# Rearranging the start of an eight-core CIN tower kernel: W2 loaded later by SyncE, half of the first tile's field loads issued from ScalarE's queue, and one h2 quarter copied by VectorE

**Profile.** One profiled execution on the slowest core, in us unless ns is written; L12 is line 12 of the kernel. 1 busy time (PEld: TensorE's weight loads), 2 busy tenths in 40 slices (PEclk: granted clock), 3 DMA queues, 4 the chain that ended last, 5 costly groups with the idle time before them and its releaser, 6 DMA issues.

```text
span 376.4 us, 4946 instructions; the slowest of 8 cores (367.1 to 376.4 us)
## 1 busy us (share of the span) xinstructions
PE 323.0 (86%) x1201; PEld 216.7 (58%) x1201; DVE 284.8 (76%) x299; ACT 243.6 (65%) x368; POOL 259.9 (69%) x181
## 2 busy tenths in 40 slices
PE   0065198897499999999999999999999999699997
PEld 0043085654266665666665666666665567459686
DVE  0321298893699979998999898989998997887610
ACT  0620647952599469947985797689759973974821
POOL 4776057888099969997999799767865575555410
PEclk9985569999699999999999999999999999999996
DMA  6765599389939957874686749463923140000000
GB/s 183 207 114 102 134 182 199 45 221 176 192 42 183 218 91 172 178 146 81 141 175 118 136 79 209 83 165 72 215 47 105 51 90 2 0 1 3 0 0 2
DMA packets 22945, 42.89 MB, mean 114 GB/s; under 512 B 15445, under 2 KB 17710, under 8 KB 20818
## 3 DMA queue, kind: packets, MB, share of 16 engines
q1 hardware_dynamic: 17622, 38.33, 47.5%
q0 software_dynamic: 2560, 0.66, 3.5%
q10 hardware_dynamic: 2735, 3.58, 3.5%
...
## 4 chain that ended last, share of the span: by engine, by line
PE 61%; DMA 13%; ACT 9%; issue 7%; SPq 7%; DVE 2%; ACTq 0%; POOL 0%; DVEq 0%; POOLq 0%
PE bank L660 25%; PE bank L649 22%; PE bank L637 11%; DMA x_rows<-embedding_rows 6%; ACT bank L780 5%; DMA x_pairs<-x_rows 4%; ACT z_hi_pool L759 3%; SPq L456 3%; DMA embedding_rows<-in_tables,table_row 2%; SPq L462 2%; PE bank L696 2%; DVE z_pool L569 1%; SPq L450 1%; PE bank L683 1%; DMA ids_and_starts<-in_ids_and_starts 1%
## 5 line engine op out<-in xcount | busy, mean ns | idle before, releaser
L371 POOL TENSOR_TENSOR z_lo_pool<-z_pool,z_hi_pool 128x1024 fp32r<-128x1024 f32 (+4 forms) x96 | 182.1, 1904 | 68.4 <-ACT z_hi_pool L759 59.0
L660 PE MATMUL bank<-z_full,w_full 128*128 128x512 f32 (+6 forms) x318 | 134.0, 558 | 0.0
L759 ACT ACTIVATE z_hi_pool<-z_pool 128x1024 fp32r<-128x1024 f32 (+4 forms) x98 | 82.6, 859 | 55.9 <-DVE z_pool L569 53.7
L780 ACT ACTIVATE bank<-bank,b 32x512 f32<-32x512 f32 (+1 forms) x144 | 85.9, 597 | 35.7 <-remote 17.8
L569 DVE TENSOR_TENSOR z_pool<-x_wide,bank 128x1024 f32<-128x1024 f32 (+2 forms) x90 | 83.7, 954 | 18.9 <-ACT bank L780 18.8
L408 POOL DMA_INDIRECT embedding_rows<-in_tables,table_row x80 | 77.2, 965 | 29.7 <-DVE z_lo_pool L371 14.0
L660 PEld LDWEIGHTS bank<-z_full,w_full 128*128 128x128 f32 (+3 forms) x318 | 61.1, 194 | 46.4 <-issue 41.4
L649 PE MATMUL bank<-z_hi_pool,w_hi 128*128 128x512 f32 (+5 forms) x169 | 71.1, 425 | 8.1 <-ACT z_hi_pool L759 7.6
L569 DVE TENSOR_TENSOR z_full<-x_wide,bank 128x1536 f32<-128x1536 f32 (+5 forms) x45 | 70.7, 1570 | 0.7 <-PE bank L660 0.6
L649 PE MATMUL bank<-z_hi_pool,w_lo 128*128 128x512 f32 (+5 forms) x169 | 62.3, 373 | 0.0
L637 PE MATMUL bank<-z_lo_pool,w_hi 128*128 128x512 f32 (+5 forms) x169 | 60.9, 429 | 0.3 <-POOL z_lo_pool L371 0.3
...
## 6 DMA issues: line engine op xcount, KB each, us to landing
...
embedding_rows<-in_tables,table_row POOLq DMA_INDIRECT x80
...
```

The lines of the kernel that those rows point to most:

```text
L371: eng.tensor_tensor(lo[r], z_of(kind, n)[r, m, cols], hi[r].bitcast(F32), ALU.subtract).then_inc(lo_made[kind], 1)
L660: ins = nc.tensor.matmul(acc[:, cols], w_of, z_full[r, n % FULL_RING, c - c0, cols], start=(c == 0), stop=(final and c == c1 - 1))
L759: nc.scalar.activation(z_hi[kind][r, n % HI_RING[kind], m, 0:COLS[j]], z_of(kind, n)[r, m, 0:COLS[j]], ACT.Copy).then_inc(hi_made[kind], 1)
L780: nc.scalar.activation(h[q * QUARTER:(q + 1) * QUARTER, cols], acc[src, cols], ACT.Relu, bias=bias[src, :]).then_inc(done, 1)
```

**Old kernel.**

- device time, median of 3 runs: 378.77 us (375.97 to 379.69)
- span of the profiled execution, slowest core (core 1): 376.4 us
- spans of the eight cores in it: 367.1 to 376.4 us
- median of the runs less that span: 2.4 us
- PE / DVE / ACT / POOL busy on core 1: 323.0 / 284.8 / 243.6 / 259.9 us
- moved by DMA on core 1: 42.89 MB

**Reference program.**

```python
# e: (2048, 39, 16), gathered from 39 embedding tables, one row each per sample and field
h = e
for i in range(3):                                  # Wr: (39, Fk, 128); Fk = 39, 64, 64
    out = relu(einsum('bfd,bgd,fgs->bsd', e, h, Wr) + b[:, None])
    if i != 2:
        h, direct = out[:, :64], out[:, 64:]
    else:
        direct = out
    outs.append(direct)
z = concatenate(outs, axis=1).sum(axis=-1)          # (2048, 256)
h = relu([z, dense] @ W_top1 + b_top1)              # 272 -> 512
h = relu(h @ W_top2 + b_top2)                       # 512 -> 256
y = h @ W_top3
```

**Change tried.**

1. **W1 and W2 arrive sorted.** On the host, the chunks that are split into hi and lo come first. The others (7 of 20 in W1, 8 of 20 in W2) are loaded straight into `w_full`, with no ACT copy. The split ones are rounded and subtracted in two pieces per layer.
2. **W2 later.** ACT's queue no longer loads W2; SP issues its two parts after the store of tile 1 and ahead of tile 1's wrap. ACT rounds W2's two pieces after the roundings of L1(0), and POOL, not DVE, makes the two `w_lo` pieces, ahead of its first L0(1) unit.
3. **SP stores and wraps tile 1** (before: ACT), between the wide loads of tile 0 and the base of tile 1.
4. **ACT's queue issues half of tile 0's loads**: the second pairs (3 DMAs) and quarters 2 and 3 of the three wide parts (6 DMAs). SP keeps the base, the first pairs and quarters 0 and 1.
5. **POOL gathers half of tile 2 ahead** (5 of 10), the other 5 one by one after its first units of tile 0.
6. **Top weights later**: `load_top` after tile 4's wrap instead of tile 2's.
7. **h2's last quarter by VectorE**: ACT writes h2_A in 3 steps, DVE copies quarter 0 to quarter 3 within PSUM. FINISHES_AT_ONCE goes from 5 to 4.
8. The three biases come in one DMA.

```diff
-FINISHES_AT_ONCE = QUARTERS + 1
-LATE_FINISH = ((("h2", 5),), (("h2", 6),), (("h2", 7),), (("h2", 8), ("h1", 0)),
+A_COPIES = (QUARTERS, QUARTERS - 1)
+FINISHES_AT_ONCE = QUARTERS
+LATE_FINISH = ((("h2", 4),), (("h2", 5),), (("h2", 6),), (("h2", 7), ("h1", 0)),
-FINISHES = 2 * QUARTERS + 1
+FINISHES = (2 * QUARTERS + 1, 2 * QUARTERS)
+HI_PIECES = {1: ((0, 5), (5, SPLIT_CHUNKS[1])), 2: ((0, SPLIT_CHUNKS[2] // 2), (SPLIT_CHUNKS[2] // 2, SPLIT_CHUNKS[2]))}
+EARLY_OF_TILE2 = GATHERS[2] // 2
...
+        def wide_weights_hi(eng, layer, piece):
+            slots = slice(*HI_PIECES[layer][piece])
+            eng.activation(w_hi[layer][:, slots, :], w_raw[layer][:, slots, :], ACT.Copy).then_inc(w_hi_made[layer], 1)
+        def wide_weights_lo(eng, layer, piece):
+            slots = slice(*HI_PIECES[layer][piece])
+            eng.wait_ge(w_hi_made[layer], piece + 1)
+            eng.tensor_tensor(w_lo[layer][:, slots, :], w_raw[layer][:, slots, :],
+                              w_hi[layer][:, slots, :].bitcast(F32), ALU.subtract).then_inc(w_lo_made[layer], 1)
+        def load_split_weights(eng, layer):
+            eng.dma_start(w_raw[layer][:, :, :], t[f"W{layer}"][:, 0:SPLIT_CHUNKS[layer] * P].rearrange(
+                "r (c s) -> r c s", s=P)).then_inc(w_loaded[layer], 16)
+        def load_plain_weights(eng, layer):
+            eng.dma_start(w_full[layer][:, :, :], t[f"W{layer}"][:, SPLIT_CHUNKS[layer] * P:CHUNKS[layer] * P].rearrange(
+                "r (c s) -> r c s", s=P)).then_inc(w_full_loaded[layer], 16)
...
 # GpSimd
-            for j in range(AHEAD):
-                gather(j, range(GATHERS[j]))
+            gather(0, range(GATHERS[0]))
+            gather(1, range(GATHERS[1]))
+            gather(2, range(EARLY_OF_TILE2))
...
+                late = list(range(EARLY_OF_TILE2, GATHERS[2])) if j == 0 else []
                 for i, (layer, u) in enumerate(los):
+                    if j == 0 and (layer, u) == (0, split_units(0)[0]):
+                        for piece in range(len(HI_PIECES[2])):
+                            wide_weights_lo(pool, 2, piece)
...
+                    if late:
+                        gather(2, [late.pop(0)])
...
 # SyncE
             store_fields(0)
-            wait_stored(0)
+            sp.wait_ge(x_stored[0], 16 * STORES[0])
             load_base(0)
-            load_pairs(0)
+            load_pairs(sp, 0, (0,))
             for part, (t0, t1) in enumerate(FIRST_WIDE):
-                load_wide(0, t0, t1, first_wide_loaded[part])
+                load_wide(sp, 0, t0, t1, first_wide_loaded[part], (0, 1))
+            store_fields(1)
+            load_split_weights(sp, 2)
+            load_plain_weights(sp, 2)
+            wait_stored(1)
+            wrap_rows(sp, 1)
             for j in range(LAST):
                 wait_z_made(sp, j, 0)
-                if j == 0:
-                    wait_stored(1)
                 load_base(j + 1)
                 sp.wait_ge(x_wrapped, 16 * (j + 1))
...
-                if j == 0:
+                if j == 2:
                     wait_weights(sp, (1, 2))
                     load_top()
...
 # VectorE, ahead of products(j, 2); these wait for steps 0 to 2 and for h2_copied
+                dve.wait_ge(out1, FINISHES[1] * j + 1)
+                h2 = h_bank[h_place(j, H2_A)]
+                nc.vector.tensor_copy(h2[(QUARTERS - 1) * QUARTER:P, 0:COLS[j]], h2[0:QUARTER, 0:COLS[j]]
+                                      ).then_inc(h2_copied, 1)
...
 # ScalarE
-            for l in (1, 2):
-                act.dma_start(w_raw[l][:, :, :], t[f"W{l}"].rearrange("r (c s) -> r c s", s=P)).then_inc(w_loaded[l], 16)
-            for b, src in ((b0, t["b0"]), (b1, t["b1"]), (b2, t["b2"])):
-                act.dma_start(b[:, :], src.rearrange("(p o) -> p o", o=1)).then_inc(biases_loaded, 16)
+            load_split_weights(act, 1)
+            load_plain_weights(act, 1)
+            act.dma_start(biases[:, :], t["biases"]).then_inc(biases_loaded, 16)
             act.wait_ge(w0_added, 1)
             for u, _, _ in units(0):
-                weight_hi(0, u)
+                first_weight_hi(u)
+            act.wait_ge(w_loaded[1], 16)
+            wide_weights_hi(nc.scalar, 1, 0)
             for part in wrap_parts(0):
                 wait_first_gathers(act, part)
                 store_part(act, 0, part).then_inc(x_stored[0], 16)
-            act.wait_ge(w_loaded[1], 16)
-            for u, _, _ in units(1):
-                weight_hi(1, u)
-            act.wait_ge(w_loaded[2], 16)
-            for u in W2_FIRST_UNITS:
-                weight_hi(2, u)
-            act.wait_ge(biases_loaded, 16 * 3)
+            wide_weights_hi(nc.scalar, 1, 1)
+            act.wait_ge(x_stored[0], 16 * STORES[0])
+            load_pairs(act, 0, (1,))
             copy_x(0)
-            act.wait_ge(gathered[1], 16 * GATHERS[1])
-            for part in store_parts(1):
-                store_part(act, 1, part).then_inc(x_stored[1], 16)
-            act.wait_ge(x_stored[1], 16 * STORES[1])
-            wrap_rows(act, 1)
-            for step in range(FINISHES):
+            for part, (t0, t1) in enumerate(FIRST_WIDE):
+                load_wide(act, 0, t0, t1, first_wide_loaded[part], (2, 3))
+            act.wait_ge(biases_loaded, 16)
+            for step in range(FINISHES[0]):
                 finish(0, 0, step)
...
+                if j == 0:
+                    act.wait_ge(w_loaded[2], 16)
+                    for piece in range(len(HI_PIECES[2])):
+                        wide_weights_hi(nc.scalar, 2, piece)
```

More of the change, by code:

```diff
@@ L160, with split_chunks_first @@
 FIRST_WIDE = list(zip([0] + FIRST_ENDS[:-1], FIRST_ENDS))
-W2_FIRST_UNITS = [u for u, _, c1 in units(2) if 2 * c1 <= WIDE_CHUNKS + 2]
+HI_PIECES = {1: ((0, 5), (5, SPLIT_CHUNKS[1])), 2: ((0, SPLIT_CHUNKS[2] // 2), (SPLIT_CHUNKS[2] // 2, SPLIT_CHUNKS[2]))}
+def split_chunks_first(layer):
+    plain = [c for u, c0, c1 in units(layer) for c in range(c0, c1) if kind_of(layer, u) == "full"]
+    return [c for c in range(CHUNKS[layer]) if c not in plain] + plain
 assert all(X_SLOTS in (c1 for _, _, c1 in units(l)) for l in (1, 2))
@@ L765, in finish @@
                 cols = slice(0, COLS[j])
[L766 removed]
+                copies_a = A_COPIES[layer]
+                if step == copies_a + QUARTERS:
                     if j >= 2:
```

128 lines of the change are left out of this document (62 added, 66 removed).

**Predicted.** Bound: arrival of fields before own(2), PE's pace after it. On core 1, -11.75 us to own(2) and -3.3 in the steady part give 361.4; with 0.6 for the slowest core and 2.4 to the median, 364.4 us, range 359.5 to 372.

**Outcome.** Change in run time: -3.0%.

| | before | after |
|---|---|---|
| device time, median | 378.77 us (375.97 to 381.32, 5 runs) | 367.33 us (365.12 to 369.05, 5 runs) |
| ratio, 95% interval | | 0.9697 [0.9634, 0.9759] |
| span of the profiled execution, slowest core | 376.4 us | 363.6 us |
| spans of the eight cores | 367.1 to 376.4 us | 360.5 to 363.6 us |

The account below looks back on a forecast made before the run.

Parts of the forecast that it names:

- What bounds the kernel: Whole kernel: after own(2) it runs at PE's pace, before it at the pace at which fields arrive.
- Part 5: Top weights away from tile 2: its pairs come 9.1 us sooner, more than the 7.7 us waited; own(2) at 84.8.
- Part 6: h2's last quarter on DVE: a copy of 0.65 us closes PE's 0.48 us gap per tile, worth 3.3 us.
- Part 1: First 20 us: without W2's 1280 KB ahead, tile 0's rows arrive 3 us sooner (bounds 0 and 4.4).
- Part 2: Tile 0's loads from two queues: layer 0's finish at 30 to 31 us, 1.5 us of it from second pairs.
- Part 3: Tile 1's chain of store, W2, wrap and pairs: pairs issued at 36 us (bounds 33.5 and 42), own(1) at 52.
- W2 before the wrap: Sign of being wrong, at the start: tile 1's pairs issued at 40 us or later.
- Part 4: POOL's W2 low parts (3.6 us) and five late gathers (about 1 us each): hidden but for 1.5 us (bounds 0 and 5).
- The sum: Core 1: own(2) -11.75 and steady part -3.3 us give 361.4, slowest core 362, run median 364.4.
- The fields come no sooner: Rival on the start: tile 1's pairs stay at 42, own(1) at 57.5, own(2) at 88.8; 367.8 us, chance 0.24.
- The rival of the slower side: POOL holds tile 2's late gathers past about 62 us, pairs a queue's length later: 381.9 us; slower by over 1%, chance 0.05.
- DVE did not become the bound: Rival on steady tiles: DVE's copy comes on top, a tile takes 37.2 us; about 372.6 us, chance 0.09.

Follow-up runs that it names:

- a3_h2_by_act: The changed kernel with the h2 copy undone, so ScalarE writes all four quarters again: 371.01 us, ratio 0.9823 to the kernel before.
- b5: The changed kernel with W2 loaded by ScalarE's queue right behind W1, ahead of the first gathers: 365.93 us, ratio 0.9660 to the kernel before.
- b2: The changed kernel with W2's two loads on ScalarE's queue behind its wide rows of tile 0: 366.23 us, ratio 0.9623 to the kernel before.
- b6: The changed kernel with W2 loaded behind tile 1's pairs, its roundings and low parts behind those of L0(1): 366.67 us, ratio 0.9685 to before.
- c0: The kernel before with only the later top weights and VectorE's copy of h2's last quarter: 369.13 us, ratio 0.9691 to the kernel before.

**Why the prediction came out as it did, by its steps.**

**What bounds the kernel.** Right: from own(2) on the kernel runs at PE's pace, and own(2) on the slowest core set the old time. One reading was off: the 0.96 us of waiting that the text gives to own(1) of core 1 belongs to tile 2's first pairs, and own(1) waited 0.29. The sum of 31.3 us uses it in the right place.

**Part 5, the top weights: right.** Alone, 8.6 us were measured (interval 6.3 to 10.8), 7.7 taken in the rival's sum. The wait of own(2) fell to 0 to 1.7 us on all cores, and no wide rows became late.

**Part 6, the copy: right in mechanism, 3.3 us perhaps too little.** A copy takes 0.70 us (0.65 taken). Measured by time, the part is worth 3.9 us alone, with an interval of 2.5 to 5.2 that includes 3.3, and 4.8 us in the changed kernel. A steady tile became 0.63 us shorter, but not every tile did: from own(2) to own(8) core 1 went from 217.8 to 215.0 us, 0.48 us for each of six tiles, just as taken. What was taken too small is the end: 0.45 us, where own(8) to the end took 62.0 to 65.5 us before and 60.1 to 63.5 after (62.3 to 64.5 in a3_h2_by_act). How much of that is the clock is open.

**Part 1: right in the trace, not seen in own(1).** Tile 0's base is issued at 15.8 to 17.1 us, the 3 us sooner that were said (18.5 to 19.8 before), but b5 beside b2 shows own(1) no later when this is undone.

**Part 2: the 1.5 us of the second queue are zero.** Layer 0's finish starts at 30.35 us with two queues and at 30.54 with one on core 4; it was forecast at 30 to 31 and lies at 30.4 to 34.3 over the cores. The Trainium skill, "DMA: Bandwidth & Descriptors", section "Issuing engines are not separate DMA queues", says that issuing from several engines saves only the time to issue; the two traces agree.

**Part 3, the step that failed: tile 1's pairs issued at 36 and own(1) at 52 on the slowest core.** They were issued at 38.4 to 40.8, and own(1) was at 56.4 on core 4. I had put W2 in front of the wrap with 4.4 us, at the 288 GB/s of the first loads, issued at 29.5 and landed at 34, and the wrap landed at 35.5. In the trace W2 takes 7.4 to 9.3 us from issue to landing: on core 4 it is issued at 31.35 while tile 1's store is still under way, the engines move 45 to 56 GB/s until 34 us and 197 to 282 GB/s after it, and W2 lands at 40.60. The wrap landed 3 to 5 us later than forecast, and b2 and b6 show W2 as the cause: with it out of the way, about 2 us instead of 6.8 on core 4. I had named this as the sign of being wrong, "W2 before the wrap".

**Part 4, the second step that was mis-sized: POOL "hidden but for 1.5 us".** PE waits 3.2 to 7.6 us for POOL's low parts, 0.2 to 1.0 before. I counted five late gathers as about 1 us each against a cover, without placing them one by one between the units, where each delays the next low part by 1.2 us. On cores whose fields come early (1 and 3, own(1) 51.8 and 52.0) own(1) to own(2) took 33.3 to 33.5 us, 2.0 to 2.2 over the 31.3 without waits of before; on core 5, which waited 6.71 us for its pairs, 30.1. Beside c0, as shown above, the excess is mostly lower clock on core 1 and mostly idle PE on core 3; the forecast had no term for the clock.

**The sum.** For core 1 own(1) was to be 52 and was 51.79, own(2) was to be 84.8 and was 85.11. That is in part luck: the pairs were issued 2.4 us late, at 38.37, and own(1) came 13.4 us after them where 16 was taken. Core 4 was at 87.26, and c0 shows that the 4 us which the start was to add to part 5 (11.75 less 7.7) did not turn into time. The span is 1.6 us above the forecast's 362, which on this core is the tail: 62.0 us from own(8) to the end before, 63.5 after, with two stretches of lower clock, where core 0 needs 60.1. Another 1.3 us are the distance from profiled span to median of the runs, 3.7 us here and 2.4 in the forecast: the profiled execution was the shortest of the five, 365.12 us.

**The rivals.** "The fields come no sooner" gives the right time (367.8) and half of the right reason: only parts 5 and 6 pay clearly, and W2 stands before the wrap. Its other half, SyncE's slow issue, did not stay in this profile (six wide loads of tile 0 in 3.1 to 5.6 us, against twelve in up to 10.3), and own(1) did not stay at 57.5. The rival of the slower side had its condition met: the last late gather of tile 2 landed at about 64 (63.94 on core 5) and the store was issued at 64.0 to 66.6, past the point of 62 that I had set and well past the 55 that I had expected. It cost no slot of 22 us: on core 1 the DMA engines moved only 62 GB/s from 60 to 66 us, and the wrap behind the store was issued 2.7 us after it, 5.1 us on core 4. DVE did not become the bound: 34.94 of 36.00 us, and PE without a gap.
